# Setup inside the first attention stage, biases spread by products with ones, and the first keys and values made ahead of x

**Trace summary.** The page is one execution under the profiler, slowest core; times in us unless marked ns, Lnnn a source line. Parts: engine busy times, 40 slices in busy tenths (PEclk is TensorE's granted clock), DMA queues, the critical chain, the costliest instruction groups (busy, mean ns, idle before and its releaser), DMA issues. The chain is left out here.

```text
span 1036.6 us, 24350 instructions
## 1 busy us (share of the span) xinstructions
PE 922.1 (89%) x8850; PEld 671.1 (65%) x8891; DVE 642.6 (62%) x1298; ACT 649.0 (63%) x1829; POOL 451.5 (44%) x518
## 2 busy tenths in 40 slices
PE   2899999988986869999936999999999999999856
PEld 1667777775543437777725677777777777777622
DVE  5466666644775534444423777777777777776665
ACT  1689988872444424444413888777887778777612
POOL 4357777636470000000013655666555655555510
PEclk9799999997998979999967999999999999999989
DMA  8200100001365421221130000000000000000002
GB/s 316 67 29 29 43 12 12 7 2 55 108 200 167 140 88 62 83 77 57 38 117 11 7 7 7 7 8 7 7 7 7 6 2 3 2 2 3 1 6 81
DMA packets 22962, 48.91 MB, mean 47 GB/s; under 512 B 3520, under 2 KB 14272, under 8 KB 22592
## 3 DMA queue, kind: packets, MB, share of 16 engines
q1 hardware_dynamic: 20160, 38.97, 11.6%
q0 software_dynamic: 2688, 8.39, 2.4%
HBM read 37.39 MB, written 9.96 MB: 46 GB/s over the span
## 5 line engine op out<-in xcount | busy, mean ns | idle before, releaser
L1716 POOL TENSOR_TENSOR CE<-CE,Crs 128x1024 f32<-128x1024 f32 x64 | 123.3, 1927 | 122.0 <-DVE Crs L1977 122.0
L1790 PE MATMUL CpP<-Ckv,wide 128*128 128x256 bf16 (+1 forms) x1536 | 142.3, 249 | 3.4 <-POOL Ckv L1706 3.4
L1790 PEld LDWEIGHTS CpP<-Ckv,wide 128*128 128x128 bf16 x1536 | 120.0, 99 | 21.0 <-POOL Ckv L1706 4.0
L1622 ACT ACTIVATE CE<-CpS,Clow 128x256 f32<-128x256 f32 x256 | 118.0, 487 | 0.8 <-DVE Clow L1973 0.8
L1982 DVE TENSOR_TENSOR CPT<-CpP,CPT 128x512 bf16<-128x512 f32 x128 | 85.3, 678 | 32.4 <-ACT CPT L1629 32.1
L1710 POOL TENSOR_TENSOR CkT<-Cwhole,CkT 128x512 bf16<-128x512 f32 x64 | 74.5, 1164 | 43.8 <-ACT CkT L1610 43.8
L1629 ACT ACTIVATE CPT<-CpP 128x512 bf16<-128x512 f32 x128 | 75.3, 602 | 25.4 <-PE CpP L1835 22.3
L1790 PE MATMUL CpP<-wide,Ckv 128*128 128x512 bf16 x353 | 86.6, 380 | 3.6 <-ACT Cwhole L1605 2.2
L410 ACT ACTIVATE AE<-ApS,Alow 128x128 f32<-128x128 f32 x256 | 89.8, 388 | 0.0
L1369 PE MATMUL Bbank<-Bwe,Bxh 128*128 x528 | 84.5, 318 | 1.0 <-DVE Bxh L1417 1.0
L1973 DVE TENSOR_REDUCE Clow<-CpS 128x4 f32<-128x1024 f32 x64 | 77.6, 1212 | 0.0
(11 more groups left out here) (260 smaller groups left out, 2042.1 us busy)
## 6 DMA issues: line engine op xcount, KB each, us to landing
Bstage<-in_B_we SPq DMA_DIRECT2D x28, 544.0 KB, 3.6
Bstage<-in_C_w POOLq DMA_DIRECT2D x8, 512.0 KB, 4.0
slots<-zero SPq DMA_DIRECT2D x22, 128.0 KB, 4.1
Bxs<-slots SPq DMA_DIRECT2D x22, 128.0 KB, 2.3
results<-Bysb SPq DMA_DIRECT2D x22, 128.0 KB, 1.7
Awst<-in_B_ws SPq DMA_DIRECT2D x4, 544.0 KB, 3.7
xres<-in_x SPq DMA_DIRECT2D x4, 512.0 KB, 7.6
AcT<-in_ctxT SPq DMA_DIRECT2D x16, 128.0 KB, 2.0
```

What stands on the lines that cost most here:

```text
L1622: ins = act.activation(E[:, g, s], pS[g % 2][:, s], ACT.Exp, bias=low[:, g, s:s + 1], scale=-1.0, accum_out=sums[:, g, s:s + 1])
L1716: pool.tensor_tensor(E[:, g], E[:, g], rs[:, g].unsqueeze(2).broadcast_to([P, 4, NK]), ALU.mult).then_inc(s_En, 1)
L1790: mm = pe.matmul(out, lhs(a, k), rhs(c, k), start=(i == 0), stop=(i == 3 * KT - 1))
```

**Timings so far.**

| what | value |
|---|---|
| time, median of 3 runs (lowest to highest) | 1038.3 us (1036.15 to 1043.04) |
| the profiled execution's own time, its span | 1038.35 us, 1036.6 us |
| busy: TensorE, VectorE, ScalarE, GpSimd | 922.1, 642.6, 649.0, 451.5 us |
| first product of TensorE starts | 15.39 us |
| first instruction of stage A on VectorE starts | 3.87 us |
| last of the angle steps starts, lasts (VectorE) | 8.37, 0.23 us |
| a transfer of gates, of pos, from issue to landing | 2.5, 2.3 us |
| kv weights (512 KB), biases (512 KB), from issue to landing | 5.3, 6.3 us |
| mean granted TensorE clock over the span | 0.949 |

**Computes.**

```python
x = x + tanh(g_xattn[0]) * attention(layernorm(x), ctx, ctx, Wq, bq, Wk, bk, Wv, bv, Wp, bp, pos)   # stage A
x = x + tanh(g_ffn[0])   * experts(layernorm(x), ...)                                              # stage B
x = x + tanh(g_xattn[1]) * resampler(ctx, layernorm(x), ...)                                       # stage C
x = x + tanh(g_ffn[1])   * linear_fp8(x, ...)                                                      # stage D

def attention(query, key, value, ...):            # 16 batches of 128 rows, 256 columns, 16 heads of 16
    q = query @ Wq.T + bq;  k = key @ Wk.T + bk;  v = value @ Wv.T + bv
    q, k = rope2d(q, pos), rope2d(k, pos)         # row 0 is not rotated
    return softmax(q @ k.T / 4) @ v @ Wp.T + bp
```

**Change tried.** The setup block is gone; its work stands at the head of stage A's engine programs, without a barrier after it. The biases arrive as one row of 4 KB in place of 128 copies, and two products of a column of ones with that row spread them over the partitions in PSUM, from where ScalarE copies them to `bias`. k and v of batch 0 are projected before x is turned, and VectorE takes them out of `pKV` before the turned x of batch 1 goes there. The first part of x is one batch in place of four; its statistics stand between the angle steps and the sines, those of batches 1 to 3 behind the bias of k and v. The order of the transfers changes, and later parts of x keep four batches each.

```diff
 @block.sync
+                sp.dma_start(C["pos"][:], T["pos"]).then_inc(C["s_pos"], 16)
+                sp.dma_start(brow[:], T["A_bias"].partition_broadcast(1)).then_inc(s_brow, 16)
+                sp.dma_start(tg[:], T["gates"].partition_broadcast(P)).then_inc(C["s_g"], 16)
                 load(0)
+                sp.dma_start(wkv[:], T["A_wkv"]).then_inc(s_wkv, 16)
+                load_x(0)
                 sp.dma_start(wq[:], T["A_wq"]).then_inc(s_w, 16)
-                sp.dma_start(bias[:].rearrange("p w n -> p (w n)"),
-                             T["A_bias"].partition_broadcast(P)).then_inc(s_w, 16)
...
+                load_x(1)
                 load(1)
                 sp.dma_start(wp[:], T["A_wp"]).then_inc(s_wp, 16)
+                for c in range(2, len(XPARTS)):
+                    load_x(c)
...
 @block.gpsimd
-                pool.wait_ge(s_w, 16 * 2)
+                pool.wait_ge(s_b4, 2)
                 pool.tensor_scalar(bias[:, 1, :], bias[:, 1, :], -DH0 ** -0.5, None, ALU.mult).then_inc(s_bias, 1)
+                stats_gpsimd(pool, 0)
                 pool.wait_ge(C["s_tanh"], 1)
 
                 pool.tensor_scalar(bias[:, 3, :], bias[:, 3, :], tg[:, 0:1], None, ALU.mult).then_inc(s_bias, 1)
                 pool.wait_ge(s_bias, 2)
-                stats_gpsimd(pool, 0)
+                stats_gpsimd(pool, 1)
                 pool.wait_ge(s_tabs, 1)
...
 @block.scalar
+                act.wait_ge(C["s_g"], 16)
+                act.activation(tg[:], tg[:], ACT.Tanh).then_inc(C["s_tanh"], 1)
+                act.wait_ge(s_bp, 2)
+                for i in range(2):
+                    act.activation(bias[:, 2 * i:2 * i + 2], pS[i][:].rearrange("p h t -> p (h t)").rearrange(
+                        "p (w n) -> p w n", w=2), ACT.Copy).then_inc(s_b4, 1)
                 act.wait_ge(s_tab, ANGLE_STEPS)
...
 @block.tensor
+                pe.wait_ge(C["s_m"], 6)
+                pe.wait_ge(s_brow, 16)
+                for i in range(2):
+                    pe.matmul(pS[i][:].rearrange("p h t -> p (h t)"), one_row[:], brow[:, 2 * i * D:2 * (i + 1) * D],
+                              start=True, stop=True).then_inc(s_bp, 1)
...
+                project_kv(0)
                 for n, b, a, z, w, e in steps():
...
-                    if b is not None:
+                    if b is not None and b >= 1:
                         project_kv(b)
...
 @block.vector
                 link(dve.tensor_scalar(red[:, 2], red[:, 2], PI, -PI, ALU.min, ALU.max))
+                statistics(0)
                 dve.wait_ge(s_sin, 2)
...
-                statistics(0)
-                dve.wait_ge(s_rstd, 1)
                 for n, b, a, z, w, e in steps():
                     if n is not None:
-                        dve.wait_ge(s_rstd, n // GC + 1)
+                        dve.wait_ge(s_rstd, part_of(n) + 1)
                         norm(n)
                     if n == 0:
+                        dve.wait_ge(s_bias, 1)
+                        bias_kv(0)
+                        statistics(1)
+                    if n == 1:
                         dve.wait_ge(s_bias, 2)
...
                     if b is not None:
-                        bias_kv(b)
+                        if b >= 1:
+                            bias_kv(b)
                         bias_q(b)
...
-GC = 4
+XPARTS = ((0, 1), (1, 4), (4, 8), (8, 12), (12, 16))
```

More of the change, by code:

```diff
@@ L104, in stage_rope_attention @@
         bias = sb("bias", [P, 4, D])
+        brow = sb("brow", [1, 4 * D])
+        one_row = sb("one_row", [1, P])
         xn = sb("xn", [P, 2, D])
@@ L151, in stage_rope_attention @@
         s_wkv = sem("kv_weights_in")
-        s_w = sem("q_weights_and_biases_in")
+        s_w = sem("q_weights_in")
+        s_brow = sem("biases_in")
+        s_bp = sem("biases_in_psum")
+        s_b4 = sem("biases_spread")
         s_wp = sem("output_weights_in")
@@ L262, in _ @@
             def _(sp):
-                sp.dma_start(wkv[:], T["A_wkv"]).then_inc(s_wkv, 16)
                 def load(b):
@@ L267, in load, with load_x @@
                     sp.dma_start(cT[:, b % 2], T["ctxT"][b]).then_inc(s_ct[b % 2], 16)
+                def load_x(c):
+                    bs = slice(*XPARTS[c])
+                    sp.dma_start(xres[:, bs], T["x"][:, bs]).then_inc(C["s_x"][c], 16)
+                sp.dma_start(C["pos"][:], T["pos"]).then_inc(C["s_pos"], 16)
+                sp.dma_start(brow[:], T["A_bias"].partition_broadcast(1)).then_inc(s_brow, 16)
+                sp.dma_start(tg[:], T["gates"].partition_broadcast(P)).then_inc(C["s_g"], 16)
                 load(0)
+                sp.dma_start(wkv[:], T["A_wkv"]).then_inc(s_wkv, 16)
+                load_x(0)
                 sp.dma_start(wq[:], T["A_wq"]).then_inc(s_w, 16)
-                sp.dma_start(bias[:].rearrange("p w n -> p (w n)"),
-                             T["A_bias"].partition_broadcast(P)).then_inc(s_w, 16)
-                for c in range(1, NB // GC):
-                    bs = slice(GC * c, GC * (c + 1))
-                    sp.dma_start(xres[:, bs], T["x"][:, bs]).then_inc(C["s_x"][c], 16)
+                load_x(1)
                 load(1)
                 sp.dma_start(wp[:], T["A_wp"]).then_inc(s_wp, 16)
+                for c in range(2, len(XPARTS)):
+                    load_x(c)
                 sp.dma_start(cx[:], T["ctx"]).then_inc(s_cx, 16)
@@ L294, in _ @@
             def _(pool):
+                s_m = C["s_m"]
+                ident = C["ident"]
+                pool.memset(one_row[:], 1.0).then_inc(s_m, 1)
+                pool.memset(ident[:], 0.0).then_inc(s_m, 1)
+                pool.memset(C["half"][:], -0.5).then_inc(s_m, 1)
+                pool.memset(C["eps"][:], EPS).then_inc(s_m, 1)
+                pool.memset(first[:], 0.0).then_inc(s_m, 1)
+                pool.memset(rest[:], 0.0).then_inc(s_m, 1)
+                pool.wait_ge(s_m, 6)
+                pool.affine_select(out=ident[:], in_=ident[:], compare_op=ALU.not_equal, fill=1.0, base=0,
+                                   pattern=[[-1, P]], channel_multiplier=1).then_inc(C["s_ident"], 1)
+                pool.affine_select(out=first[:], in_=first[:], compare_op=ALU.not_equal, fill=1.0, base=0,
+                                   pattern=[[0, 1]], channel_multiplier=1).then_inc(C["s_masks"], 1)
+                pool.affine_select(out=rest[:], in_=rest[:], compare_op=ALU.is_equal, fill=1.0, base=0,
+                                   pattern=[[0, 1]], channel_multiplier=1).then_inc(C["s_masks"], 1)
+                pool.memset(C["zero"][:], 0.0).then_inc(C["s_zero"], 1)
                 pool.memset(v2[:], 0.0).then_inc(s_zero, 1)
                 pool.memset(q3[:, :, KSTACK:SLOT], 0.0).then_inc(s_zero, 1)
-                pool.wait_ge(s_w, 16 * 2)
+                pool.wait_ge(s_b4, 2)
                 pool.tensor_scalar(bias[:, 1, :], bias[:, 1, :], -DH0 ** -0.5, None, ALU.mult).then_inc(s_bias, 1)
+                stats_gpsimd(pool, 0)
                 pool.wait_ge(C["s_tanh"], 1)
@@ L368, in _ @@
                         rope_k(b)
-                    if b is not None and b + 1 < NB // GC:
-                        stats_gpsimd(pool, b + 1)
+                    if b is not None and b + 2 < len(XPARTS):
+                        stats_gpsimd(pool, b + 2)
             @block.scalar
             def _(act):
+                act.wait_ge(C["s_g"], 16)
[4 more added lines that the diff above has]
+                        "p (w n) -> p w n", w=2), ACT.Copy).then_inc(s_b4, 1)
                 act.wait_ge(s_tab, ANGLE_STEPS)
@@ L449, in _ @@
             def _(pe):
+                pe.wait_ge(C["s_m"], 6)
[3 more added lines that the diff above has]
+                              start=True, stop=True).then_inc(s_bp, 1)
                 pe.wait_ge(C["s_ident"], 1)
-                pe.wait_ge(s_zero, 2)
                 def turn_x(n, w):
                     t = n if n is not None else w + 4
-                    wait(pe, s_kb, min(t, NB))
-                    wait(pe, s_v, min(t, NB))
+                    pe.wait_ge(s_kb, min(max(t, 1), NB))
+                    pe.wait_ge(s_v, min(max(t, 1), NB))
                     if t > NB:
@@ L486, in project_kv @@
                     pe.wait_ge(s_ct[b % 2], 16 * (b // 2 + 1))
-                    pe.wait_ge(s_xT, b + 1)
+                    if b >= 1:
+                        pe.wait_ge(s_xT, b + 1)
                     for k in range(KT):
@@ L508, in project_q @@
                     if b == 0:
-                        pe.wait_ge(s_w, 16 * 2)
+                        pe.wait_ge(s_w, 16)
+                        pe.wait_ge(s_xT, 1)
                     free("q", 0, b)
@@ L516, in turn_q @@
                 def turn_q(b, h):
+                    if b == 0:
+                        pe.wait_ge(s_zero, 2)
                     pe.wait_ge(s_q3, 3 * (b + 1))
@@ L634, in link, with statistics @@
                     dve.wait_ge(s_tab, n_tab[0])
+                def statistics(c):
```

(36 more changed lines are left out.)

**Estimate beforehand.** A chain of single instructions in the first 25 us was taken to bound the kernel; 6.2 us saved there, 3.6 from k and v, gave 1038.3 - 6.2, about 1032 us, 8 times in 10 between 1027 and 1037.

**Effect.** Change in run time: -0.64%.

The kernel after the change takes 1029.89 us (median of 20 runs, 1024.53 to 1037.93); the kernel before, run beside it, 1038.2 us (20 runs, 1031.23 to 1043.04). The ratio is 0.9936 with a 95% interval of 0.991 to 0.9962: faster by 0.64%, which is 6.6 us of 1038.2, and between 3.9 and 9.3 us by the interval. The two medians lie 8.3 us apart, which the interval holds too. The forecast was 1032 us, 1027 to 1037.

What follows compares the result with a forecast made beforehand.

Steps and rivals of the forecast that it cites:

- the chain bounds the start: First 25 us: a chain of single instructions, not the load of an engine, bounds the kernel; the change acts there alone.
- the pipeline keeps the gain: From 40 us on TensorE is busy 57 to 58.5 of 60 us, so the start's 6.2 us should last.
- the rotation of the first k 6.2 us earlier: Start of stage A: rotation of k and bias of q put at 14.6 us, against 20.81 before.
- The one wait that the change adds: Before batch 1: statistics of batches 1 to 3 and 1.04 us of GpSimd hold k's rotation and q's bias.
- The products with ones: Spreading the bias row at the start: two products put at some 3.6 us, to about 7.2 us.
- batch 0 normalised at 10.4 us: Start: scaled biases near 9 us, deviation of batch 0 near 10.4; batch 0 normalised then, 4.4 us earlier.
- 3.6 of the 6.2 us from k and v ahead: Start: k and v of batch 0 run in the shadow of the tables, so their 3.58 us leave the chain.
- the bias row landing near 3.5 us: Start: the bias row's transfer should land near 3.5 us, ahead of its two products.
- The rival, a further stretch at a low clock: Stretches of 60 us: one more at clock 0.91 costs up to 7.4 us, ending at 1039.5; no separate chance given.

**Why the prediction was right in its time, and where its steps missed.**

**The main cause.** The change makes the chain of waits at the start shorter, and the first scores of the first attention start at 22.11 us in place of 27.67. Those 5.56 us are still there at the last products of the last stage (1031.6 to 1026.2, 5.4 us), and the time fell by 6.6 us (3.9 to 9.3). Six kernels with first scores between 22.11 and 27.67 us had lowest times that rose with them, from 1024.53 to 1030.59 us, but for one pair 0.31 us apart (25.24 and 25.55 us: 1028.77 and 1028.20).

**Held: the chain bounds the start, and the pipeline keeps the gain.** The forecast put the rotation of the first k 6.2 us earlier, at 14.6 us; it starts at 14.94, 5.87 earlier. The one wait that the change adds, the statistics and reciprocal deviations of batches 1 to 3, ends there as forecast, with GpSimd's 0.90 us from 14.07 on. The products with ones were put at 3.6 us and took 3.75. That the rotation came so near is in part luck: batch 0 was normalised 0.8 us later than forecast, and the steps from there to the rotation took 3.74 us in place of 4.2.

**Missed: batch 0 normalised at 10.4 us, held by the biases.** It was normalised at 11.20, 3.6 us earlier than before and not 4.4. The biases and the deviation of batch 0 were there at 9.67; the tables of VectorE were not. ScalarE's copies of the biases stand ahead of the sines (6.65 to 7.74 us), and a table load of 1.28 us follows them, which before the change lay in idle time from 3.83 us on. So the sines started at 9.05, while the angles had been ready from 7.57. With the copies left out and the biases brought by a 512 KB transfer the sines started at 7.59; but then the biases landed at 10.6, and the first scores came 1.78 us later. On the table load the Trainium skill, "ScalarE: Activation LUTs", section "What ACT_TABLE_LOAD costs", states 1283 ns for the load and a further 1380 ns of drain; the load agrees (1.28 us), while the sines begin 0.02 us after it ends, so no drain stands behind it here.

**Missed: 3.6 of the 6.2 us from k and v ahead.** With k and v projected behind x again, the first scores came 1.87 us later (23.98); with k and v ahead as the only change to the kernel before, they came 2.12 us earlier (25.55). The 3.58 us do leave the chain, but another wait ends soon behind. After the change it is the one for the deviations of batches 1 to 3: the rotation of k starts as they end (14.94 us), and the bias of q follows the normalising of batch 1 behind them, though the q products ended at 14.49. With k and v behind x the two came 2.44 and 2.72 us later, and TensorE's rate took back some of that: it turned q and the next x within 1.31 us in place of 2.36. In the kernel before with k and v ahead alone, q holds the chain: TensorE may turn x only after VectorE has taken k and v out of the bank (16.27 us, though x was normalised by 15.50), and its q products took 2.05 us. The rotation of k came 4.83 us earlier there and the bias of q only 1.52.

**Missed: the setup block has no term of its own.** The forecast had the bias row landing near 3.5 us and went on from there. It landed at 2.87, and with the block and its barrier put back at 5.88; the whole chain then shifts by 3.0 us and the first scores by 3.13. The bias row brings that about: with the block back the angles were ready at 9.08 us, 1.51 later than after the change, and the sines came 3.01 later, behind the copies of the biases. A block with the row asked for inside it was not run. The 3.13 us are the largest of the four parts, ahead of k and v ahead (1.87), the biases by products (1.78) and the small first part of x (0.95). Their sum is 7.73 us, more than the 5.56 of all together: what a part is worth depends on which others are there. How the 5.56 us divide among the parts has therefore no single answer; the new order of the transfers was not undone by itself.

**The rival, a further stretch at a low clock, did not come.** In the two profiled executions the low stretch behind the first scores is there before and after (0.73 and 0.74 over 20 us), moved forward with the work. Over all runs the median of the mean granted clock is 0.953 after the change (20 runs) and 0.953 before (the 38 runs beside the experiments). The stretch does not always lie there: with four batches in the first part of x, and with k and v behind x, those 20 us show 1.00, and the lower level of the clock (0.50) came earlier, from 15 to 21 us in the one and from 24 to 30 in the other. Single times of one kernel differ by up to 15 us (1028.77 to 1043.50 with the setup block back) and go with the mean granted clock; how much of that this one stretch makes is not shown. Why the clock falls there was not tried.

**What to carry to other kernels.**

At the start of a pipeline, list for each engine what the first long stage waits for, and end the list at the first instruction that the steady state begins with; a barrier there is paid by every transfer that stands behind it (3.0 us here for the bias row), also by those that need nothing of what it guards. Size a part of a change by the wait that ends second: k and v were 3.58 us of work and worth 1.9 to 2.1 at the first scores, as another wait ended soon behind: q in one kernel, the deviations of batches 1 to 3 in the other. When the time of a run swings with the granted clock, compare kernels by an early event and by runs of a like clock, and check at late events that the difference arrives. The early event is not free of TensorE's rate either: between the end of q's rotation and the first scores the seven kernels took 3.42 to 4.31 us.

**What was not expected of the hardware.**

The two products with ones (four instructions in the trace, 1x512 each) took 3.75 us, the same as the four of k and v with 128 rows (128x512): a product with a single row was no cheaper.

A bias row of 4 KB landed 1.63 us after its issue (1.24 to 2.87), 512 KB of copies 6.3 to 7.0 us after theirs. The Trainium skill, "SBUF — State Buffer", section "The DMA setup-cost knee", gives a fixed cost of about 2 us for any transfer, and the row stayed 0.4 us below it; its fit (2 us and bytes over 436 GB/s) would give an estimated 3.2 us for 512 KB, and among the other transfers of this start the measured time is twice that.

The rate of TensorE after a gap is not told by the gap alone. The q products of batch 0 took 1.15 us after the change, where x was turned after a gap of 2.00 us, and 2.05 us with the setup block back, after a gap of 2.04 us; 2.05 us also after gaps of 3.2 to 3.6 us. The granted clock does not tell it either: it reads 1.00 from 15 to 19 us with the setup block back, where the q products took 2.05. The slowest and the usual k and v product after the change, 1220 and 592 ns, stand about as its two clock levels of 1.2 and 2.4 GHz do.
